# Few-key output products of two heads issued together in every second cycle, from three buffers

## The chip, the core and the metric

One core of one Trainium2 chip runs the whole program. The metric is the device time of one execution in microseconds (us); a comparison uses the median of several executions.

## The reference: what is computed

A decoder layer over x of 8 x 128 tokens with 512 features: a polynomial layer with a gated feed-forward part, then cross-attention of 32 heads, then a second gated feed-forward part, each followed by a layer norm. What matters here is the attention:

```python
h_q = (x @ w_q.T).reshape(b, lq, H, DH)                 # x is RMS-normed, H = 32, DH = 128
h_k = (key_value_states @ w_k.T).reshape(b, lk, H, DH)
h_v = (key_value_states @ w_v.T).reshape(b, lk, H, DH)
score = jnp.einsum('bqhd,bkhd->bhqk', h_q, h_k) + position_bias[None]
score = jax.nn.softmax(jnp.where(m, score, -jnp.inf), axis=-1)
attn = jnp.einsum('bhqk,bkhd->bqhd', score, h_v).reshape(b, lq, H * DH)
out = attn @ w_out.T
```

The mask m lets through at most the last 32 of the 128 keys of each batch element with these inputs.

## The kernel before, in words

The program is written out by hand for each engine, with semaphores between them; nothing is scheduled automatically. The batch is cut into two halves of four elements. A flag read at run time picks the attention path: with at most 32 keys in use per batch element the "few" path (`attention(True)`), and else a general one.

**Cycles.** The attention runs 64 cycles `n`, one for each pair of a half and a head. They come in four blocks of 16 (`BLOCK`): cycles 0 to 15 and 32 to 47 are "shared" (`shared(n)`): there the keys and values of a head are projected for both halves at once, and one half's are kept for the next block. Cycles 16 to 31 and 48 to 63 are "late": no values are projected, and the kept ones are used. Steps run ahead by different amounts: in cycle `n` TensorE issues

1. the query products of head n+6 (`queries`, L737),
2. in cycles 25 to 31 the keys of head n+7 (`keys`, by `passes`, L561),
3. the transpose of the probabilities of head n-1 (`turn`, L799),
4. the output products of head n-2 (`weigh`, L870),
5. in cycles 0 to 8 and 32 to 40 the keys of head n+7 (L561),
6. in shared cycles the values of head n (`values`, L561),
7. the rotated values of head n-1 (`outer`, L848: values times the head's piece of w_out),
8. in cycles with n % 4 of 1 and 2 one half of the scores of the next group of four heads (`group_scores`, L750 and L772).

**The output products.** On the few path `weigh(n)` multiplies, for each of the four batch elements `b` of the half, 32 rows of turned probabilities (`prob_t`) with 32 rows of rotated values (`u_sb`), and adds into `acc[b]`:

```python
rows = slice(b * FEW, (b + 1) * FEW)
mm = pe.matmul(acc[b][:], prob_t[par][rows, 0:P], u_sb[par][rows, :], start=begins, stop=ends,
```

Each of these four matmuls is issued by the hardware as two, so a head has eight. `prob_t` and `u_sb` have two buffers each (`par = n % 2`).

**The other engines.** In each cycle ScalarE copies what TensorE left in PSUM, in an order of its own that it keeps to: in shared cycles the queries (`t_ring`, L1192), the turned probabilities (`prob_t`, L1199), the kept half and the ring of keys (L1182, `k_ring`, L1185), the high part of the next head's value weights (`split_v(n+1)`, L1101, which waits for the load of `wv`), the values (L1215, `v_sb`, L1218), the rotated values (`u_sb`, L1225), the exponentials (L1206). In late cycles 16 to 24 and 48 to 56 `k_ring` comes first, right behind the last cycle's exponentials. VectorE does the masks, maxima, sums and divisions.

The waits that matter below:

- `values(n)` waits for `turned_ok` of head n-1: it writes the PSUM bank out of which ScalarE copies `prob_t`.
- `outer(n-1)` waits for `k_ok` of head n+7, for `u_ok` of head n-2 and for the values: it writes the PSUM bank that the keys and `u_sb` come out of.
- `turn(n-1)` waits for the division of VectorE and for `v_ok` of head n-1.
- SyncE issues the loads of a cycle in one row: `wq` and `wqi`, `wk`, `wo` (`load_o(n+2)`, L329), `wv` (`load_v(n+2)`, L323). `load_o` waits for the output products of the head that used the buffer four heads ago:

```python
if n >= WO_RING:
    sp.wait_ge(out_used, n - WO_RING + 1)
```

The main loop of TensorE, which sets the order, is in the function below.

Of the kernel before, what the change touches and what calls it, by code (L numbers as in the profile page):

```python
# [30 lines left out]
P = 128  # L31
# [3 lines left out]
U8 = mybir.dt.uint8  # L35
# [84 lines left out]
def decoder_kernel(nc, xT, ctxT, ctxF, x_tok, mask, consts, ad, a1, b1, ax, wqn, wvh, bx, bias, biasF, w3, out):  # L120
    with ExitStack() as ctx:
# [3 lines left out]
        def two(name, shape, dt=F32):  # L125
            return [sb(f"{name}{i}", shape, dt) for i in range(2)]
# [33 lines left out]
        wqi, wk, wo = two("wqi", [P, D]), two("wk", [P, D]), [sb(f"wo{i}", [P, D]) for i in range(WO_RING)]  # L160
        gated = sb("gated", [P, N])
        wk.append(gated)
        u_sb = two("u_sb", [P, D])

        hidden = [pair0[:, 0:N], pair0[:, N:]]
        delta, delta_kept = pair1[:, 0:N], pair1[:, N:]
# [10 lines left out]
        v_sb = two("v_sb", [P, N])  # L177
        score = [sb(f"score{i}", [P, HB, P]) for i in range(GH)]
        prob = two("prob", [P, HB, P])
        prob_t = two("prob_t", [P, N])  # L180
        bias_sb = two("bias_sb", [P, GH * P])

        piece_raw = [prob_t[0][:], prob_t[1][:], prob[0][:].rearrange("p b k -> p (b k)"), prob[1][:].rearrange("p b k -> p (b k)"),
                     v_sb[0][:], v_sb[1][:]]
        piece = [raw.bitcast(I32) for raw in piece_raw]
        mask_words = sb("mask_words", [P, BATCH, SEQ // 4], U32)
        mask_u8 = mask_words[:].bitcast(U8)
        mask_add = [sb(f"mask_add{j}", [P, BATCH, P], BF16) for j in range(GH)]
        few_add, key_scale = sb("few_add", [P, BATCH, FEW]), sb("key_scale", [P, 2])
        row_valid = sb("row_valid", [P, BATCH])  # L190
        neg_max = sb("neg_max", [P, HB])
        row_sum, row_inv = sb("row_sum", [P, HB]), sb("row_inv", [P, HB])
# [32 lines left out]
        wo_dma = [sem(f"wo_dma{i}") for i in range(WO_RING)]  # L225
        wk_hi_ok, wk_lo_ok, wv_hi_ok, wv_lo_ok = sem("wk_hi_ok"), sem("wk_lo_ok"), sem("wv_hi_ok"), sem("wv_lo_ok")
        kept_k_ok, kept_v_ok = sem("kept_k_ok"), sem("kept_v_ok")
        bias_dma = [sem("bias_dma0"), sem("bias_dma1")]
# [51 lines left out]
        def _(sp):  # L280
# [12 lines left out]

            def load_bias(g):

                if g >= 2:
                    sp.wait_ge(score_mm, (g - 1) * GH)
                sp.dma_start(bias_sb[g % 2][:], bias[head_of(g * GH) // GH]).then_inc(bias_dma[g % 2], 16)

            def load_q(n):  # L300

# [73 lines left out]

            sp.wait_ge(stage_lo_ok, staged(1))
            load_k(0)
            load_q(0)
            load_k(1)
            sp.wait_ge(a_lo_ok, A30)  # L380
# [1 line left out]
            load_q(1)  # L382
            for n in range(2):
                load_v(n)
                load_bias(n)
            load_o(0)
            load_k(2)

            for n in range(-LEAD_K, HN):
                if n < 0:  # L390
                    load_k(n + LEAD_K + WK_RING)
                if 2 <= n + LEAD_T + 2 < HN:
                    load_q(n + LEAD_T + 2)
                if n == -1:
                    for m in range(1, WO_RING):
                        load_o(m)
                if 0 <= n and WK_RING <= n + LEAD_K + WK_RING < HN:
                    load_k(n + LEAD_K + WK_RING)
                if WO_RING <= n + 2 < HN:
                    load_o(n + 2)  # L400
                if 2 <= n + 2 < HN:
                    load_v(n + 2)
                if n == 2 * BLOCK:
                    sp.wait_ge(few_lo_ok, 1)
                    load_a(A30, A30 % 2, w3[0][:, 0:2 * D])
                if n % GH == 1 and 2 <= n // GH + 2 < HALVES * GROUPS:
                    load_bias(n // GH + 2)
                if n == LOAD_30:
                    sp.wait_ge(t_mm, HN)
                    load_a(A30 + 1, (A30 + 1) % 2, w3[1][:, 0:2 * D])  # L410
                    load_b(T30, T30 % 2, w3[0][:, 2 * D:])
# [29 lines left out]
        def _(pool):  # L441
# [61 lines left out]


            load_stage(1, xT[1])
            pool.dma_start(mask_words[:], mask).then_inc(mask_dma, 16)
# [49 lines left out]
        def _(pe):  # L556
# [126 lines left out]
            def attention(few):  # L683
# [60 lines left out]
                def add_bias(n, g, j):  # L744

                    if few:
                        if g == 0:
                            pe.wait_ge(few_bias_ok, 2)
                        for k, rows in enumerate((few_bias_hi, few_bias_lo)):
                            pe.matmul(bank[2][:].rearrange("p (b k) -> p b k", b=HB), ident_r[:],  # L750
                                      rows[:, head_of(g * GH) // GH, :].unsqueeze(1).broadcast_to([P, HB, P]), start=(k == 0), stop=False,
                                      skip_group_check=True)
                    else:
                        pe.wait_ge(bias_dma[g % 2], 16 * (g // 2 + 1))
                        rows = bias_sb[g % 2][:].rearrange("p (h k) -> p h k", h=GH)
# [76 lines left out]
                def outer(n):  # L832


                    half, par, slot = half_of(n), n % 2, n % WO_RING
                    pe.wait_ge(v_ok, n + 1)
                    if n >= 1:
                        pe.wait_ge(u_ok, n)
                    pe.wait_ge(k_ok, min(n + LEAD_K + 2, HN))
                    pe.wait_ge(kept_k_ok, shared_count(min(n + LEAD_K + 1, HN - 1)))  # L840
                    if few:
                        pe.wait_ge(wo_dma[slot], 16 * (n // WO_RING + 1))
                        if shared(n):
                            few_values = v_sb[par][:, half * P:(half + 1) * P]
                        else:
                            pe.wait_ge(kept_v_ok, shared_count(n - BLOCK))
                            few_values = kept_v[n % BLOCK]
                        mm = pe.matmul(bank[1][:], few_values, wo[slot][:], start=True, stop=True)  # L848
                    else:
                        pe.wait_ge(turned_ok, n + 1)  # L850
                        for b in range(HB):
                            mm = pe.matmul(bank[1][:, b * P:(b + 1) * P], v_sb[par][:, b * P:(b + 1) * P],
                                           prob_t[par][:, b * P:(b + 1) * P], start=True, stop=True)
                    mm.then_inc(u_mm, 1)

                def weigh(n):


                    part = {0: 2, BLOCK: 3, 3 * BLOCK: 4}.get(n)
                    par, slot, begins, ends = n % 2, n % WO_RING, part is not None, n + 1 in ATTENDED.values()  # L860
                    pe.wait_ge(turned_ok, n + 1)
                    pe.wait_ge(u_ok, n + 1)
                    if not few:
# [25 lines left out]
                for n in range(-LEAD_K, HN + 1):  # L889
# [15 lines left out]
                        keys(n + LEAD_K)  # L905
                    if n >= 1:
                        turn(n - 1)
                    if n == HN:
                        weigh(n - 2)
                    if few and late:  # L910
                        values(n)
                    if 2 <= n < HN:
                        weigh(n - 2)
                    if not few and 0 <= n < HN and j < 2:
                        for m in range(n + 1, n + 2 + j):
# [27 lines left out]

                pe.wait_ge(added_ok, HN)
                up(A30 % 2, 0, HALVES * F1, last=True, into=bank[2])
                pe.wait_ge(u_ok, HN)
                weigh(HN - 1)


# [69 lines left out]
        def _(act):  # L1019
# [174 lines left out]
            def copy_turned(n):  # L1194

                act.wait_ge(turned_mm, n + 1)
                if n >= 2:
                    act.wait_ge(out_used, n - 1)
                act.activation(prob_t[n % 2][:], bank[3][:], ACT.Copy).then_inc(turned_ok, 1)  # L1199

            def exponentials(n):

# [17 lines left out]
            def copy_outer(n):  # L1220

                act.wait_ge(u_mm, n + 1)
                if n >= 2:
                    act.wait_ge(out_used, n - 1)
                act.activation(u_sb[n % 2][:], bank[1][:], ACT.Copy).then_inc(u_ok, 1)  # L1225

            for n in range(-LEAD_K, HN):
                late = n >= 0 and not shared(n)
# [88 lines left out]
        def _(dve):  # L1317
# [162 lines left out]
            for h in range(HALVES):  # L1480
# [63 lines left out]
                if h == 0:  # L1544


                    flag = many[:, BATCH + 1:BATCH + 2]
                    dve.wait_ge(many_ok, 3)
                    dve.tensor_scalar(key_scale[:, 0:1], flag, MASKED, None, ALU.mult).then_inc(key_scale_ok, 1)
                    dve.tensor_scalar(key_scale[:, 1:2], flag, -MASKED, MASKED, ALU.mult, ALU.add).then_inc(key_scale_ok, 1)  # L1550
                    dve.wait_ge(key_scale_ok, 2)
                    dve.tensor_scalar(few_add[:], mask_u8[:, :, SEQ - FEW:], key_scale[:, 1:2], None, ALU.mult).then_inc(key_scale_ok, 1)
                    for j in range(GH):
                        dve.tensor_scalar(mask_add[j][:], mask_u8, key_scale[:, 0:1], MASKED, ALU.mult, ALU.subtract).then_inc(key_scale_ok, 1)
                    dve.wait_ge(key_scale_ok, 3 + GH)
                    for j in range(GH):
                        own = mask_add[j][:, :, j:SEQ:GH]
                        dve.tensor_tensor(own, own, few_add[:], ALU.add).then_inc(mask_ok, 1)
# [226 lines left out]
```

## Time and profile before

| | us |
|---|---|
| three runs | 733.9, 734.25, 735.08 |
| median | 734.25 |
| span of the profiled execution | 734.8 |
| TensorE busy in the span | 711.3 (97%) |
| VectorE busy | 523.6 (71%) |
| ScalarE busy | 408.0 (56%) |

The profile gives for the profiled execution its span from the first to the last instruction, 734.8 us, which lies between the second and the third of the runs; the median of the runs is 0.55 us below it. The attention's cycles lie between about 250 and 604 us of the span. In a timeline a row is an engine's instruction or several alike in a row: its start, the time it took, the engine (PE is TensorE's matmul, PEld its weight load, ACT ScalarE, DVE VectorE, SPq the queue of SyncE), the line, what it writes and reads, how many, and in brackets the idle time before it with what ended it. The end of a matmul is modelled, so the distance from its start to the next start is the safer number.

### The profile page before, as it was taken

Reading aid. Unit: us, or ns where it says so; the run is one execution under the profiler, and the core shown is the slowest. Engines: PE = TensorE matmul, PEld = TensorE weight load, DVE = VectorE, ACT = ScalarE, POOL = GpSimd, SP = SyncE. Lnnn points to the kernel's source line nnn. Section 1 sums busy time; section 2 is a strip of 40 time slices with the busy share of each in tenths; the row PEclk is TensorE's granted clock in tenths of the full one; section 3 lists DMA queues with packets and bytes.
Section 4 is the critical chain, followed back from the end, with each engine's and each line's share of the span. In section 5 each row is a group of like instructions: output and inputs, shape, how many; then the busy total and the mean of one; then the engine's idle time right before and its main releaser. Section 6 shows DMA issues by size and latency. Waiting matters only on the chain.

```text
span 734.8 us, 12334 instructions
## 1 busy us (share of the span) xinstructions
PE 711.3 (97%) x4082; PEld 554.5 (75%) x4082; DVE 523.6 (71%) x848; ACT 408.0 (56%) x747; POOL 95.5 (13%) x88
## 2 busy tenths in 40 slices
PE   9999999999999999999999999999999999999993
PEld 6788888888888888777667778876766647888882
DVE  6656578567776775766987786586699958677765
ACT  6342332324345666766776676666668754454542
POOL 2000000056001900000000000000022002303703
PEclk9999999999999999999999999999999999999997
DMA  8456542346665756576998875677697523433541
GB/s 280 172 193 223 163 167 71 116 156 205 204 223 192 247 186 205 179 230 233 297 322 289 257 257 177 200 230 228 221 302 267 188 95 115 164 129 130 178 151 60
DMA packets 70681, 145.10 MB, mean 197 GB/s; under 512 B 7920, under 2 KB 8192, under 8 KB 69984
## 3 DMA queue, kind: packets, MB, share of 16 engines
q1 hardware_dynamic: 69200, 137.26, 56.4%
q0 software_dynamic: 1200, 6.70, 2.4%
q8 instruction: 33, 0.54, 0.3%
q10 hardware_dynamic: 224, 0.39, 0.2%
q14 instruction: 24, 0.20, 0.1%
HBM read 142.23 MB, written 2.10 MB: 196 GB/s over the span
## 4 chain that ended last, share of the span: by engine, by line
PE 85%; DVE 6%; DMA 3%; issue 2%; ACT 2%; POOL 1%; SPq 0%; ACTq 0%; DVEq 0%; POOLq 0%
PE bank L561 39%; PE acc L561 17%; PE acc L870 7%; PE bank L772 7%; PE bank L737 6%; PE bank L848 6%; DMA wv<-wvh 1%; DMA a_raw<-a 1%; PE bank L750 1%; PE bank L594 1%; DMA b_raw<-b 1%; DVE score L1579 1%; DVE neg_max L1585 1%; DVE row_sum L1593 1%; PE bank L799 1%
## 5 line engine op out<-in xcount | busy, mean ns | idle before, releaser
L1320 DVE TENSOR_TENSOR a_lo<-a_raw,a_hi 128x1024 fp32r<-128x1024 f32 (+3 forms) x47 | 58.0, 1235 | 79.0 <-ACT a_hi L1032 71.5
L561 PE MATMUL bank<-feat_hi,a_hi 128*128 128x512 f32 x260 | 101.8, 392 | 0.2 <-DVE a_lo L1320 0.2
L561 PE MATMUL bank<-feat_lo,a_hi 128*128 128x512 f32 x260 | 101.2, 389 | 0.0
L561 PE MATMUL acc<-b_hi,tile_hi 128*128 128x512 f32 x224 | 87.9, 392 | 1.6 <-DVE tile_lo L1320 1.6
L561 PE MATMUL acc<-b_hi,tile_lo 128*128 128x512 f32 x224 | 87.2, 389 | 0.0
L870 PE MATMUL acc<-u_sb,prob_t 32*128 32x512 f32 x512 | 73.1, 639 | 1.6 <-ACT u_sb L1225 1.5
L1049 ACT ACTIVATE tile_hi<-pair 128x512 fp32r<-128x512 f32 x54 | 33.9, 629 | 69.5 <-DVE pair L1382 40.6
L772 PEld LDWEIGHTS bank<-t_ring,xn 128*128 128x128 f32 x512 | 62.1, 192 | 8.5 <-issue 7.2
L461 POOL TENSOR_SCALAR scale<-moments 128x4 f32<-128x4 f32 (+1 forms) x9 | 2.6, 287 | 504.5 <-DVEq L1455 504.3
L561 PE MATMUL bank<-feat_hi,a_lo 128*128 128x512 f32 x172 | 67.0, 389 | 0.0
L1192 ACT ACTIVATE t_ring<-bank 128x512 f32<-128x512 f32 x64 | 38.2, 596 | 50.7 <-PE bank L737 50.4
L772 PE MATMUL bank<-t_ring,xn 128*128 128x128 f32 x512 | 62.3, 275 | 0.0
L1593 DVE TENSOR_REDUCE row_sum<-prob 128x4 f32<-128x512 f32 x64 | 43.7, 683 | 25.9 <-ACT prob L1206 24.6
L561 PEld LDWEIGHTS bank<-feat_hi,a_hi 128*128 128x128 f32 x260 | 48.8, 188 | 11.4 <-DVE a_lo L1320 1.2
L561 PEld LDWEIGHTS bank<-feat_lo,a_hi 128*128 128x128 f32 x260 | 48.8, 188 | 9.9
L561 PE MATMUL acc<-b_lo,tile_hi 128*128 128x512 f32 x136 | 52.9, 389 | 0.0
L561 PEld LDWEIGHTS acc<-b_hi,tile_hi 128*128 128x128 f32 x224 | 42.0, 188 | 12.4 <-issue 1.7
L1058 ACT ACTIVATE gated<-bank 128x512 f32<-128x512 f32 x20 | 12.0, 598 | 68.1 <-PE bank L561 68.1
L1039 ACT ACTIVATE b_hi<-b_raw 128x512 fp32r<-128x512 f32 x56 | 34.8, 623 | 26.4 <-PE acc L561 20.9
L1320 DVE TENSOR_TENSOR b_lo<-b_raw,b_hi 128x512 fp32r<-128x512 f32 x56 | 38.9, 695 | 14.6 <-ACT b_hi L1039 14.6
L561 PEld LDWEIGHTS acc<-b_hi,tile_lo 128*128 128x128 f32 x224 | 42.1, 188 | 8.6
L1320 DVE TENSOR_TENSOR b_lo<-wv,b_hi 128x512 fp32r<-128x512 f32 x32 | 22.2, 693 | 33.5 <-ACT b_hi L1101 33.3
(160 smaller groups left out, 1681.7 us busy)
## 6 DMA issues: line engine op xcount, KB each, us to landing
wq<-wqn SPq DMA_DIRECT2D x64, 256.0 KB, 3.1
wqi<-ax SPq DMA_DIRECT2D x64, 256.0 KB, 3.8
wv<-wvh SPq DMA_DIRECT2D x64, 256.0 KB, 4.2
wo<-bx SPq DMA_DIRECT2D x64, 256.0 KB, 4.2
a_raw<-w SPq DMA_DIRECT2D x22, 512.0 KB, 3.9
wk<-ax SPq DMA_DIRECT2D x43, 256.0 KB, 3.8
a_raw<-a SPq DMA_DIRECT2D x21, 512.0 KB, 5.5
b_raw<-b SPq DMA_DIRECT2D x34, 256.0 KB, 2.7
```

The lines of the kernel that those rows point to most:

```text
L561: mm = pe.matmul(out_ap, w, x, start=start and k == 0, stop=stop and k == len(products) - 1, skip_group_check=True)
L594: mm = pe.transpose(bank_[:, t * P:(t + 1) * P], src[:, t, c * P:(c + 1) * P], ident)
L737: mm = pe.matmul(bank[0][:, c * P:(c + 1) * P], wq[par][:, c * P:(c + 1) * P], few_keys, start=True, stop=True)
L772: mm = pe.matmul(bank[2][:, b * P:(b + 1) * P].rearrange("p (k h) -> p h k", h=GH), xn[half][:, c, b * SEQ:(b + 1) * SEQ], t_ring[g % 2][: ...
L848: mm = pe.matmul(bank[1][:], few_values, wo[slot][:], start=True, stop=True)
L870: mm = pe.matmul(acc[b][:], prob_t[par][rows, 0:P], u_sb[par][rows, :], start=begins, stop=ends, skip_group_check=True)
L1039: act.activation(b_hi[par][:], b_raw[par][:], ACT.Copy).then_inc(b_hi_ok, 1)
L1049: act.activation(tile_hi[par][:], src, ACT.Copy).then_inc(tile_hi_ok, 1)
L1058: act.activation(gated[:], bank[0][:], ACT.Silu).then_inc(silu_ok, 1)
L1192: act.activation(t_ring[n // GH % 2][:, n % GH].rearrange("p c b k -> p (c b k)"), bank[0][:], ACT.Copy).then_inc(t_ok, 1)
L1320: return dve.tensor_tensor(out_ap, whole, high, ALU.subtract)
L1593: dve.tensor_reduce(row_sum[:], prob[n % 2][:], AX_X, ALU.add).then_inc(sum_ok, 1)
```

## The change

On the few path the output products are no longer issued in each cycle. In an odd cycle `n` from 3 on TensorE issues those of heads n-3 and n-2, one behind the other; an even cycle issues none. The last two heads follow together behind the last block's first `up`. `u_sb` and `prob_t` get a third buffer each. To make room, the bias has one buffer where it had two, and the words of the mask and `few_add` lie in the first buffer of `wqi`, whose first load therefore waits for the mask. On ScalarE and VectorE no instruction is added, removed or moved.

```diff
+U_RING = 3
...
-        u_sb = two("u_sb", [P, D])
+        u_sb = [sb(f"u_sb{i}", [P, D]) for i in range(U_RING)]
...
-        prob_t = two("prob_t", [P, N])
-        bias_sb = two("bias_sb", [P, GH * P])
+        prob_t = [sb(f"prob_t{i}", [P, N]) for i in range(U_RING)]
+        bias_sb = sb("bias_sb", [P, GH * P])
...
-        mask_words = sb("mask_words", [P, BATCH, SEQ // 4], U32)
-        mask_u8 = mask_words[:].bitcast(U8)
+        mask_words = wqi[0][:, 0:BATCH * SEQ // 4].bitcast(U32).rearrange("p (b k) -> p b k", b=BATCH)
+        mask_u8 = mask_words.bitcast(U8)
...
-                if g >= 2:
-                    sp.wait_ge(score_mm, (g - 1) * GH)
-                sp.dma_start(bias_sb[g % 2][:], bias[head_of(g * GH) // GH]).then_inc(bias_dma[g % 2], 16)
+                if g >= 1:
+                    sp.wait_ge(score_mm, g * GH)
+                    sp.wait_ge(bias_dma, 16 * g)
+                sp.dma_start(bias_sb[:], bias[head_of(g * GH) // GH]).then_inc(bias_dma, 16)
...
             load_k(0)
+            sp.wait_ge(mask_ok, GH + 1)
             load_q(0)
...
-                if n % GH == 1 and 2 <= n // GH + 2 < HALVES * GROUPS:
-                    load_bias(n // GH + 2)
+                if n % GH == 1 and 0 <= n // GH and n // GH + 1 < HALVES * GROUPS:
+                    load_bias(n // GH + 1)
...
                 def weigh(n):
...
-                    par, slot, begins, ends = n % 2, n % WO_RING, part is not None, n + 1 in ATTENDED.values()
+                    par, slot, begins, ends = n % U_RING, n % WO_RING, part is not None, n + 1 in ATTENDED.values()
...
                         turn(n - 1)
-                    if n == HN:
+                    if not few and n == HN:
                         weigh(n - 2)
                     if few and late:
                         values(n)
-                    if 2 <= n < HN:
+                    if few and 3 <= n and n % 2 == 1:
+                        weigh(n - 3)
+                        weigh(n - 2)
+                    if not few and 2 <= n < HN:
                         weigh(n - 2)
...
                 up(A30 % 2, 0, HALVES * F1, last=True, into=bank[2])
-                pe.wait_ge(u_ok, HN)
+                if few:
+                    weigh(HN - 2)
                 weigh(HN - 1)
...
                 act.wait_ge(turned_mm, n + 1)
-                if n >= 2:
-                    act.wait_ge(out_used, n - 1)
-                act.activation(prob_t[n % 2][:], bank[3][:], ACT.Copy).then_inc(turned_ok, 1)
+                if n >= U_RING:
+                    act.wait_ge(out_used, n - U_RING + 1)
+                act.activation(prob_t[n % U_RING][:], bank[3][:], ACT.Copy).then_inc(turned_ok, 1)
...
                 act.wait_ge(u_mm, n + 1)
-                if n >= 2:
-                    act.wait_ge(out_used, n - 1)
-                act.activation(u_sb[n % 2][:], bank[1][:], ACT.Copy).then_inc(u_ok, 1)
+                if n >= U_RING:
+                    act.wait_ge(out_used, n - U_RING + 1)
+                act.activation(u_sb[n % U_RING][:], bank[1][:], ACT.Copy).then_inc(u_ok, 1)
```

Two places of TensorE's order show what moves. The first is cycle 12, a shared one, behind the rotated values of cycle 11. The `kept_v` and `k_ring` copies and the loads are on other engines and stay. Before (names: `bank<-a_raw,wq` are the queries, `bank<-ident_r,prob` the turn, `acc<-u_sb,prob_t` the output products, `bank<-a_hi,b_hi` the first of twelve value products):

```order
L848 MATMUL bank<-wo,v_sb 128x512 [waits kept_k_ok,k_ok,wo_dma2,u_ok,v_ok]
L737 MATMUL bank<-a_raw,wq 128x128 [waits t_ok,kept_k_ok,wq_dma0,k_ok]
L737 MATMUL bank<-a_raw,wq 128x128 x3
L799 MATMUL bank<-ident_r,prob 128x128 [waits kept_v_ok,v_ok,prob_ok]
L870 MATMUL acc<-u_sb,prob_t 128x512 [waits u_ok,turned_ok]
L870 MATMUL acc<-u_sb,prob_t 128x512 x3
L561 MATMUL bank<-a_hi,b_hi 128x256 [waits k_ok,kept_k_ok,wv_lo_ok,turned_ok,wv_dma0]
```

and with the change (the lines are those of the changed program, where `weigh` issues at L874, `values` at L565 and `outer` at L852):

```order
L852 MATMUL bank<-wo,v_sb 128x512 [waits kept_k_ok,k_ok,wo_dma2,u_ok,v_ok]
L741 MATMUL bank<-a_raw,wq 128x128 [waits t_ok,kept_k_ok,wq_dma0,k_ok]
L741 MATMUL bank<-a_raw,wq 128x128 x3
L803 MATMUL bank<-ident_r,prob 128x128 [waits kept_v_ok,v_ok,prob_ok]
L565 MATMUL bank<-a_hi,b_hi 128x256 [waits k_ok,kept_k_ok,wv_lo_ok,turned_ok,wv_dma0]
```

The output products are gone from between the turn and the values; the values still wait for `turned_ok`, the copy of what the turn just left.

The second place is TensorE in the late cycles 20 and 21. Before:

```order
L737 MATMUL bank<-b_raw,wq 128x128 [waits t_ok,kept_k_ok,wq_dma0,k_ok]
L737 MATMUL bank<-b_raw,wq 128x128 x3
L799 MATMUL bank<-ident_r,prob 128x128 [waits k_ok,kept_k_ok,kept_v_ok,v_ok,prob_ok]
L870 MATMUL acc<-u_sb,prob_t 128x512 [waits u_ok,turned_ok]
L870 MATMUL acc<-u_sb,prob_t 128x512 x3
L848 MATMUL bank<-wo,kept_v 128x512 [waits kept_k_ok,wo_dma3,k_ok,kept_v_ok,u_ok,v_ok]
L737 MATMUL bank<-b_raw,wq 128x128 [waits t_ok,kept_k_ok,wq_dma1,k_ok]
L737 MATMUL bank<-b_raw,wq 128x128 x3
L799 MATMUL bank<-ident_r,prob 128x128 [waits k_ok,kept_k_ok,kept_v_ok,v_ok,prob_ok]
L870 MATMUL acc<-u_sb,prob_t 128x512 [waits u_ok,turned_ok]
L870 MATMUL acc<-u_sb,prob_t 128x512 x3
L848 MATMUL bank<-wo,kept_v 128x512 [waits kept_k_ok,wo_dma0,k_ok,kept_v_ok,u_ok,v_ok]
```

With the change:

```order
L741 MATMUL bank<-b_raw,wq 128x128 [waits t_ok,kept_k_ok,wq_dma0,k_ok]
L741 MATMUL bank<-b_raw,wq 128x128 x3
L803 MATMUL bank<-ident_r,prob 128x128 [waits k_ok,kept_k_ok,kept_v_ok,v_ok,prob_ok]
L852 MATMUL bank<-wo,kept_v 128x512 [waits kept_k_ok,wo_dma3,k_ok,kept_v_ok,u_ok,v_ok]
L741 MATMUL bank<-b_raw,wq 128x128 [waits t_ok,kept_k_ok,wq_dma1,k_ok]
L741 MATMUL bank<-b_raw,wq 128x128 x3
L803 MATMUL bank<-ident_r,prob 128x128 [waits k_ok,kept_k_ok,kept_v_ok,v_ok,prob_ok]
L874 MATMUL acc<-u_sb,prob_t 128x512 [waits u_ok,turned_ok]
L874 MATMUL acc<-u_sb,prob_t 128x512 x3
L874 MATMUL acc<-u_sb,prob_t 128x512 [waits u_ok,turned_ok]
L874 MATMUL acc<-u_sb,prob_t 128x512 x3
L852 MATMUL bank<-wo,kept_v 128x512 [waits kept_k_ok,wo_dma0,k_ok,kept_v_ok,u_ok,v_ok]
```

In the even cycle the rotated values (`bank<-wo,kept_v`) follow the turn directly, with the wait for `k_ok` that they had; the odd cycle has both heads' output products.

## Rows read from the trace of the kernel before

**Rows 1.** The page, costliest groups: TensorE's output products.

```profile
L870 PE MATMUL acc<-u_sb,prob_t 32*128 32x512 f32 x512 | 73.1, 639 | 1.6 <-ACT u_sb L1225 1.5
```

**Rows 2.** Windows, stretches of shared and late cycles: busy time by engine, clock, DMA.

```profile
304.00:350.00 46.00, 45.10 (x322) 34.31 (x320) 29.80 (x51) 31.45 (x65) 0.00 (x0) 1.00 0.70 223
350.00:387.00 37.00, 36.69 (x242) 24.13 (x242) 32.61 (x57) 28.81 (x57) 0.00 (x0) 1.00 0.92 311
```

**Rows 3.** Timeline of TensorE and its weight loads, cycle 6.

```profile
286.79 0.39 PE L737 MATMUL bank<-k_ring,wq 128*128 128x128 f32 x2
287.01 0.28 PE L799 MATMUL bank<-ident_r,prob 128*128 128x128 f32 x1
287.22 0.31 PEld L870 LDWEIGHTS acc<-u_sb,prob_t 32*128 32x128 f32 x8
287.22 1.14 PE L870 MATMUL acc<-u_sb,prob_t 32*128 32x512 f32 x8
288.29 0.39 PE L561 MATMUL bank<-a_hi,wk_hi 128*128 128x256 f32 x1
288.51 0.28 PE L561 MATMUL bank<-a_lo,wk_hi 128*128 128x256 f32 x1
288.63 0.28 PE L561 MATMUL bank<-a_hi,wk_lo 128*128 128x256 f32 x1
...
291.26 1.02 PE L848 MATMUL bank<-wo,v_sb 128*128 128x512 f32 x2
292.12 0.27 PE L772 MATMUL bank<-t_ring,xn 128*128 128x128 f32 x1
```

**Rows 4.** Timeline of TensorE and ScalarE, cycle 11.

```profile
322.10 0.28 PE L799 MATMUL bank<-ident_r,prob 128*128 128x128 f32 x1
323.48 0.36 PE L561 MATMUL bank<-a_hi,b_hi 128*128 128x256 f32 x1
...
322.79 0.59 ACT L1199 ACTIVATE prob_t<-bank 128x512 f32<-128x512 f32 x1
323.74 0.64 ACT L1101 ACTIVATE b_hi<-wv 128x512 fp32r<-128x512 f32 x1
325.19 0.28 ACT L1215 ACTIVATE kept_v<-bank 128x128 f32<-128x128 f32 x1 [0.80 <-PE bank L561]
325.36 0.59 ACT L1218 ACTIVATE v_sb<-bank 128x512 f32<-128x512 f32 x1
```

**Rows 5.** SyncE's load of wv of head 12; landings of 315 to 330 us; cycle 12's turn.

```profile
318.75 0.33 SPq L323 DMA_DIRECT2D wv<-wvh  x1
...
wqi<-ax SPq DMA_DIRECT2D x3, 256.0 KB, 3.2
wv<-wvh SPq DMA_DIRECT2D x3, 256.0 KB, 4.2
...
326.74 0.28 PE L799 MATMUL bank<-ident_r,prob 128*128 128x128 f32 x1
```

**Rows 6.** Timeline of TensorE and ScalarE, cycle 20.

```profile
366.58 0.28 PE L799 MATMUL bank<-ident_r,prob 128*128 128x128 f32 x1
367.86 1.12 PE L848 MATMUL bank<-wo,kept_v 128*128 128x512 f32 x2
...
366.90 0.59 ACT L1185 ACTIVATE k_ring<-bank 128x512 f32<-128x512 f32 x1
```

**Rows 7.** Timeline of TensorE and ScalarE, cycles 52 and 53.

```profile
550.75 1.10 PE L848 MATMUL bank<-wo,kept_v 128*128 128x512 f32 x2 [1.61 <-issue]
553.04 0.39 PE L799 MATMUL bank<-ident_r,prob 128*128 128x128 f32 x1 [0.30 <-DVE prob L1597]
...
549.97 0.58 ACT L1185 ACTIVATE k_ring<-bank 128x512 f32<-128x512 f32 x1
```

**Rows 8.** Timeline of TensorE and ScalarE, cycle 26.

```profile
396.36 1.12 PE L848 MATMUL bank<-wo,kept_v 128*128 128x512 f32 x2
...
395.45 0.59 ACT L1185 ACTIVATE k_ring<-bank 128x512 f32<-128x512 f32 x1
```

More of the change, by code:

```diff
@@ L185, in decoder_kernel @@
         piece = [raw.bitcast(I32) for raw in piece_raw]
-        mask_words = sb("mask_words", [P, BATCH, SEQ // 4], U32)
-        mask_u8 = mask_words[:].bitcast(U8)
+        mask_words = wqi[0][:, 0:BATCH * SEQ // 4].bitcast(U32).rearrange("p (b k) -> p b k", b=BATCH)
+        mask_u8 = mask_words.bitcast(U8)
         mask_add = [sb(f"mask_add{j}", [P, BATCH, P], BF16) for j in range(GH)]
-        few_add, key_scale = sb("few_add", [P, BATCH, FEW]), sb("key_scale", [P, 2])
+        few_add = wqi[0][:, BATCH * SEQ // 4:].rearrange("p (b k) -> p b k", b=BATCH)
+        key_scale = sb("key_scale", [P, 2])
         row_valid = sb("row_valid", [P, BATCH])
@@ L227, in decoder_kernel @@
         kept_k_ok, kept_v_ok = sem("kept_k_ok"), sem("kept_v_ok")
-        bias_dma = [sem("bias_dma0"), sem("bias_dma1")]
+        bias_dma = sem("bias_dma")
         const_dma, mask_dma, resid_dma, out_dma = sem("const_dma"), sem("mask_dma"), sem("resid_dma"), sem("out_dma")
@@ L384, in _ @@
                 load_v(n)
-                load_bias(n)
+            load_bias(0)
             load_o(0)
@@ L505, in _ @@
             load_stage(1, xT[1])
-            pool.dma_start(mask_words[:], mask).then_inc(mask_dma, 16)
+            pool.dma_start(mask_words, mask).then_inc(mask_dma, 16)
             pool.dma_start(ad_sb[:], ad).then_inc(mask_dma, 16)
@@ L753, in add_bias @@
                     else:
-                        pe.wait_ge(bias_dma[g % 2], 16 * (g // 2 + 1))
-                        rows = bias_sb[g % 2][:].rearrange("p (h k) -> p h k", h=GH)
+                        pe.wait_ge(bias_dma, 16 * (g + 1))
+                        rows = bias_sb[:].rearrange("p (h k) -> p h k", h=GH)
                         rows = rows[:, j, :].unsqueeze(1).broadcast_to([P, HB, SEQ])
@@ L852, in outer @@
                             mm = pe.matmul(bank[1][:, b * P:(b + 1) * P], v_sb[par][:, b * P:(b + 1) * P],
-                                           prob_t[par][:, b * P:(b + 1) * P], start=True, stop=True)
+                                           prob_t[n % U_RING][:, b * P:(b + 1) * P], start=True, stop=True)
                     mm.then_inc(u_mm, 1)
@@ L1551, in _ @@
                     dve.wait_ge(key_scale_ok, 2)
-                    dve.tensor_scalar(few_add[:], mask_u8[:, :, SEQ - FEW:], key_scale[:, 1:2], None, ALU.mult).then_inc(key_scale_ok, 1)
+                    dve.tensor_scalar(few_add, mask_u8[:, :, SEQ - FEW:], key_scale[:, 1:2], None, ALU.mult).then_inc(key_scale_ok, 1)
                     for j in range(GH):
@@ L1557, in _ @@
                         own = mask_add[j][:, :, j:SEQ:GH]
-                        dve.tensor_tensor(own, own, few_add[:], ALU.add).then_inc(mask_ok, 1)
+                        dve.tensor_tensor(own, own, few_add, ALU.add).then_inc(mask_ok, 1)
                     step1(F1 - 1, F1 - 1)
```

## Prediction

> **What bounds the kernel now.** I read the page first (span 734.8 us, in the table above). The few path is taken, since the output products use 32 rows each; all 64 heads keep TensorE busy 73.1 us [rows 1]. Then the windows, by stretch: TensorE is busy 45.1 of 46 us in shared cycles and 36.7 of 37 in late ones, at a granted clock of 1.00, its level of 2.4 GHz [rows 2]. That says TensorE sets the pace, so I first priced the products on it; then I followed, in the timelines, what TensorE's next step waits for once the products no longer stand ahead of it. The reader should see that "busy" hides this: matmul records overlap, so a wait of some 100 ns leaves no hole.
>
> **What a head's output products cost.** In cycle 6 the turn starts at 287.01, the eight matmuls at 287.22, the keys at 288.29, and the keys' second matmul 0.22 behind their first, where two in the middle of the keys lie 0.12 apart (288.51 to 288.63) [rows 3]. Matmuls of the turn's width follow each other by 0.11 (two from 286.79 to 287.01), so without the products the keys would start 0.11 behind the turn. With those 0.10 that the first keys matmul would not lose, a removal gives 1.28 - 0.11 + 0.10 = **1.27 us where nothing else holds the next step**. A head that is added behind another pays no second entry and exit. Its price lies between two rows: a lone head's 288.29 - 287.22 = 1.07, and 292.12 - 291.26 = 0.86 for two 512-column matmuls in which the second weight load is hidden [rows 3]. I take **0.86**: all eight weight loads are recorded from 287.22 to 287.53, so the second four load while the first four stream. On TensorE alone 32 pairs would save 32 x (1.27 - 0.86) = 13.1 us.
>
> A rule speaks against the 0.86, and I set it apart. The Trainium skill, "TensorE: Matmul & The Clock Gate", section "The mechanism" of Part 3, has a weight load overlap a running matmul only when its row group differs; the second head uses the first one's row groups. By that rule the price would be 1.07; the eight loads within 0.31 us in [rows 3] speak against it, and no row here has two heads in a row.
>
> **Where the removed products covered a wait.** An even cycle loses its products, an odd one gets a second head's. I go through the cycles by what stands behind the turn.
>
> *Keys behind the turn (cycles 2 to 9, 32 to 40).* Keys take some 1.5 us (288.29 to values) and cover the copy of `prob_t`, so cycles 2, 4, 6, 8, 34, 36, 38, 40 give 8 x 1.27 = 10.2. The eight odd ones (3 to 9, 33 to 39) cost 8 x 0.86 = 6.9. Cycle 32 I count at 0: ScalarE begins it with a wait for the load of `wv`, which now comes a cycle later. Sum: **-3.3**.
>
> *Values behind the turn (10 to 15, 41 to 47).* In cycle 11 `prob_t` is copied from 322.79 to 323.38 and the values start at 323.48: they wait already, and the products lie within that wait (the turn starts at 322.10) [rows 4]. So the six even cycles give nothing. In an odd one the path becomes 0.21 + 1.07 + 0.86 = 2.14 from turn to values, where it was 1.38: +0.76. Four of the seven are like that, 3.0; in 13, 41 and 45 the values now wait longer, and I count half, 1.1. Sum: +4.1.
>
> The loads add to it. `load_o(n+2)` in an even cycle waits for products that now end in the middle of cycle n+1, and `wv` stands behind it in SyncE's row. For head 12: the first head of cycle 11 is done at 322.10 + 0.21 + 1.07 = 323.4, `wo` leaves at 323.5, `wv` at some 324.0 (0.5 is my allowance for the issue ahead of it), where it left at 318.75. As second of a burst I give it the 3.2 us of `wqi`, which also goes second, rather than the median 4.2 of `wv` [rows 5]. It lands at 327.2. ScalarE then has the high part, the kept half and the values to copy: starts 0.1, 0.5 and 0.17 apart, the last one 0.59 long [rows 4], so the values are out at 328.6 and the turn of cycle 12 starts at 328.65, and not at 326.74 + 0.76 = 327.5 [rows 5]: +1.15. Head 44 is the same place: +1.15 again. Elsewhere scores or keys cover it. Against this, 13 and 45 no longer meet their late load of before; I give that 0.5. Sum of these cycles: 4.1 + 2.3 - 0.5 = **+5.9**.
>
> *Rotated values behind the turn (late cycles 16 to 31).* They need `k_ring`. In cycle 20 it is out at 367.49 and the rotated values start at 367.86, 0.37 later [rows 6]; in cycle 52, where they wait for it, they start 0.20 after it (550.55 to 550.75) [rows 7]. So an even cycle without scores behind it gives only 0.17, with 0.03 of a shorter first matmul 0.2: three of them (16, 20, 24). In cycles 26, 28 and 30 the keys stand ahead of the turn, `k_ring` ends at 396.04, the rotated values start at 396.36 [rows 8]: 0.15 each. In 18 and 22 scores ran before and `k_ring` is long out: 1.27 each. Together -3.6; the eight odd cycles cost 8 x 0.86 = 6.9. Sum: **+3.3**.
>
> *The last block and the end (48 to 64).* Up to cycle 53 VectorE's chain comes last: the rotated values of 52 wait 1.61 us behind it and the turn of 53 waits for its division [rows 7]. So nothing counts before that. Behind it seven second heads cost 7 x 0.86 = 6.0, and the removals of 54 and 58 (1.27), 56 (0.2), 60 and 62 (about 1.0, as `u_sb` or the division then comes last) and 64 (1.07) give 5.8. Sum: **+0.2**.
>
> *At nothing:* the single bias buffer (the few path reads no `bias_sb`, and its load waits for scores done a group earlier); the mask in `wqi` (VectorE makes it in the first half of layer one, SyncE reaches the first load of `wqi` behind the second; if that cover were gone, one load would wait); the third buffers (no instruction more; the copies' new waits are for products at least a cycle old). Loads of `wq` in late cycles leave about 2 us later, too, behind `wo`; DMA is busy 0.92 there [rows 2], so of these one or two may add up to 1 us, which is in the range.
>
> **Sum.** -3.3 + 5.9 + 3.3 + 0.2 = +6.1 us on the profiled execution: 734.8 + 6.1 = 740.9, and 734.25 + 6.1 = 740.35 against the median of the runs, 0.55 below that span. I forecast **740.3 us**. Bounds of this case: with loads landing at once (no 2.3) 738.1; with 4.2 us for `wv`, each of the two places 1.0 longer and four more of that kind (heads 4, 8, 36, 40) at about 0.5, 744.4.
>
> **Rivals.**
> 1. *The waits move with the shorter cycle.* If ScalarE's copies come earlier when TensorE is ahead, the cover was not needed. What I charge: six even cycles at 1.27 among the values, six at 1.1 among the rotated values, cycle 32, and 2.3 of loads: 7.6 + 6.6 + 1.3 + 2.3 = 17.8. Half of that gone gives 740.3 - 8.9 = 731.4 us, all of it 722.5; from a third gone it is faster than before. For it: TensorE's 97% and the 13.1 us that drains cost. Against it: the values start 0.10 behind `prob_t` already, and that copy stands behind TensorE's own turn. Chance 0.19 for faster.
> 2. *The two cancel.* A third of the waits gone: 734.3 us. Chance 0.09.
> 3. *The second head hides no load.* Then it pays 1.07, not 0.86: 31 times 0.21 is 6.5, and 746.8 us. The waves of four start 0.53 apart in a lone head (half of 1.07), which streaming and a load after it would give as well as streaming and a final drain. Against it stand the early load records. By the page's rule above, this is what would happen. Chance 0.14.
> 4. *The path isn't taken*, and nothing changes: excluded, since the 32-row tiles are in the trace [rows 1].
>
> **How the numbers follow.** Slower by the forecast's mechanism 0.58 (738.1 to 744.4), rival 3 0.14, rival 2 0.09, rival 1 0.19. Faster by over 0.2% (1.5 us, about what a measurement of this kernel can tell) 0.19, within 0.09, slower 0.58 + 0.14 = 0.72. The range takes the forecast's bounds, rival 2, the near half of rival 1 and some of rival 3: 731.5 to 745.5.
>
> **What would show it.** In the changed profile: in even cycles 10 to 14 and 42 to 46 the values still start some 1.4 us behind the turn; in odd ones the pair takes about 1.93 from its start to the next step (2.14 would be rival 3); in late even cycles the rotated values start 0.2 behind `k_ring`; the idle time of the high part of `wv` that the DMA ended grows, at heads 12 and 44 above all; output products' busy time falls from 73.1 to about 64 us (32 pairs of 2.0). The forecast is wrong if even cycles 10 to 14 shrink by about a microsecond, or if the span falls below 733.

## The result: 755.7 us, slower by 2.9%

The changed kernel takes 755.73 us (median of five runs, 753.35 to 758.04) against 734.25 us: a ratio of 1.0289, 95% interval 1.0272 to 1.0305. The forecast was 740.3 us, at most 745.5. The sign was right; the size was off by 15 us, and the range did not hold it.

One thing about the yardstick first. With these runs comes the span of each, and the time is 1.8 us above it (757.42 us for the span of 755.6). The profiled execution of the kernel before, with its span of 734.8, thus stands for some 736.6 us, 2.3 above the median, and not between two of the runs. The spans of other runs of that kernel lie near 733.

The profile after, first as windows over the same stretches as [rows 2]:

```profile
304.00:350.00 46.00, 40.65 (x285) 31.48 (x287) 26.00 (x45) 27.78 (x57) 0.00 (x0) 0.96 0.55 184
350.00:387.00 37.00, 34.72 (x241) 24.00 (x238) 30.76 (x54) 25.95 (x51) 0.00 (x0) 1.00 0.88 299
```

TensorE was busy 45.1 of 46 us; now it is 40.65, at a mean clock of 0.96. The shorter work on TensorE does not explain the 0.96: in the first experiment below, which issues the same products in the same order, the same stretch has a clock of 1.00. The group of output products, which answers to [rows 1]:

```profile
L874 PE MATMUL acc<-u_sb,prob_t 32*128 32x512 f32 x512 | 67.0, 639 | 0.8 <-DMA wv<-wvh 0.8
```

73.1 us have become 67.0; the forecast had about 64. What waits, by the waits view (engine, what it was to write, what it waited for: total us, times, longest), in the kernel before:

```profile
ACT b_hi L1101 <- DMA wv<-wvh: 5.3, 5, 2.1
...
SPq L329 <- PE acc L870: 25.9, 16, 4.2
```

and after:

```profile
ACT b_hi L1109 <- DMA wv<-wvh: 23.0, 14, 3.4
...
SPq L332 <- PE acc L874: 158.8, 30, 7.7
```

SyncE now stands 158.8 us in front of `wo`, waiting for output products, and ScalarE 23.0 us in front of `wv`. Cycle 12 shows how one leads to the other, in a timeline of SyncE, ScalarE and TensorE:

```profile
323.17 0.33 SPq L332 DMA_DIRECT2D wo<-bx  x1
323.60 0.38 SPq L326 DMA_DIRECT2D wv<-wvh  x1
324.02 0.44 SPq L307 DMA_DIRECT2D wq<-wqn  x1
324.50 0.43 SPq L310 DMA_DIRECT2D wqi<-ax  x1
325.03 0.38 SPq L319 DMA_DIRECT2D wk<-ax  x1
325.45 0.43 SPq L332 DMA_DIRECT2D wo<-bx  x1
325.98 0.38 SPq L326 DMA_DIRECT2D wv<-wvh  x1
...
326.53 0.63 ACT L1109 ACTIVATE b_hi<-wv 128x512 fp32r<-128x512 f32 x1 [3.00 <-DMA wv<-wvh]
327.23 0.59 ACT L1226 ACTIVATE v_sb<-bank 128x512 f32<-128x512 f32 x1
328.70 0.61 ACT L1200 ACTIVATE t_ring<-bank 128x512 f32<-128x512 f32 x1
329.18 0.62 ACT L1207 ACTIVATE prob_t<-bank 128x512 f32<-128x512 f32 x1
...
327.92 0.36 PE L803 MATMUL bank<-ident_r,prob 128*128 128x128 f32 x1 [0.58 <-ACT v_sb L1226]
329.90 0.55 PE L565 MATMUL bank<-a_hi,b_hi 128*128 128x256 f32 x1 [1.62 <-ACT prob_t L1207]
332.60 1.25 PE L852 MATMUL bank<-wo,v_sb 128*128 128x512 f32 x2
```

`wo` of head 12 leaves when the first head of the pair in cycle 11 is done, and seven loads leave behind each other. ScalarE, idle for 3.00 us, gets `wv` at 326.53; everything in its row is late from there. The turn of cycle 12 waits 0.58 for the values, and the copy of its result starts 1.26 behind it (327.92 to 329.18), where cycle 11 of before had 0.69 [rows 4]. The values wait 1.62. Then they run at half the clock, as the windows over them show:

```profile
329.90:332.60 2.70, 2.70 (x13) 2.70 (x14) 2.67 (x6) 1.02 (x2) 0.00 (x0) 0.50 0.82 306
```

2.70 us to the rotated values, where the same twelve matmuls of the change's cycle 11 take 1.52 (323.90 to 325.42).

The turn starts of all cycles tell where the time went: the length of a stretch is the distance between the first turns of it and of the next (`e1` is the first experiment below, with `wv` and `wo` out of each other's way).

(The forecast's 0.5 for cycles 13 and 45 is taken half in each of their stretches.)

| cycles | before | change | difference | e1 | difference | forecast without loads |
|---|---|---|---|---|---|---|
| 2 to 9 | 56.66 | 57.09 | +0.43 | 56.00 | -0.66 | -1.64 |
| 10 to 15 | 34.26 | 38.72 | +4.46 | 36.06 | +1.80 | +1.6 |
| 16 to 31 | 77.23 | 81.48 | +4.25 | 80.71 | +3.48 | +3.3 |
| 32 to 40 | 62.02 | 61.60 | -0.42 | 59.69 | -2.33 | -1.64 |
| 41 to 47 | 41.96 | 46.98 | +5.02 | 43.70 | +1.74 | +2.0 |
| 48 to the last turn | 65.37 | 73.47 | +8.10 | 66.91 | +1.54 | +0.2 |

The difference of the change is 21.84 us over these, that of e1 5.57; by the medians they are 21.5 and 6.4.

### The profile page after: what moved, and what is told of

The parts are those of the page before. It is cut to its first block, busy times and chain, and to the rows that moved or that the text cites. A ratio compares the mean times of both kernels' runs of the same rounds, so it can differ in the third digit from the quotient of the medians.

```text
span 755.6 us, 12347 instructions
## 1 busy us (share of the span) xinstructions
PE 709.6 (94%) x4082; PEld 561.1 (74%) x4082; DVE 522.3 (69%) x848; ACT 407.2 (54%) x747; POOL 97.0 (13%) x88
## 4 chain that ended last, share of the span: by engine, by line
PE 86%; DMA 5%; issue 3%; ACT 2%; DVE 1%; SPq 1%; POOL 1%; ACTq 0%; DVEq 0%; POOLq 0%
PE bank L565 37%; PE acc L565 17%; PE acc L874 8%; PE bank L776 7%; PE bank L741 7%; PE bank L852 7%; DMA wv<-wvh 3%; DMA b_raw<-b 1%; PE bank L803 1%; PE bank L754 1%; PE bank L598 1%; DMA a_raw<-a 1%; POOL resid L538 1%; ACT t_ring L1200 0%; SPq L332 0%
## 5 line engine op out<-in xcount | busy, mean ns | idle before, releaser
L565 PE MATMUL bank<-feat_hi,a_hi 128*128 128x512 f32 x260 | 101.8, 391 | 0.1
L565 PE MATMUL bank<-feat_lo,a_hi 128*128 128x512 f32 x260 | 101.2, 389 | 0.0
L565 PE MATMUL acc<-b_hi,tile_hi 128*128 128x512 f32 x224 | 87.9, 392 | 2.0 <-DVE tile_lo L1328 2.0
L565 PE MATMUL acc<-b_hi,tile_lo 128*128 128x512 f32 x224 | 87.2, 389 | 0.0
L874 PE MATMUL acc<-u_sb,prob_t 32*128 32x512 f32 x512 | 67.0, 639 | 0.8 <-DMA wv<-wvh 0.8
L565 PE MATMUL bank<-feat_hi,a_lo 128*128 128x512 f32 x172 | 67.0, 389 | 0.0
L565 PEld LDWEIGHTS bank<-feat_hi,a_hi 128*128 128x128 f32 x260 | 48.8, 188 | 11.3 <-DVE a_lo L1328 1.2
L565 PEld LDWEIGHTS bank<-feat_lo,a_hi 128*128 128x128 f32 x260 | 48.8, 188 | 10.0
L565 PE MATMUL acc<-b_lo,tile_hi 128*128 128x512 f32 x136 | 52.9, 389 | 0.0
L1233 ACT ACTIVATE u_sb<-bank 128x512 f32<-128x512 f32 x64 | 38.5, 602 | 24.8 <-PE bank L852 22.9
L565 PEld LDWEIGHTS acc<-b_hi,tile_hi 128*128 128x128 f32 x224 | 42.0, 188 | 12.9 <-DVE b_lo L1328 1.8
```

What stands on the lines that cost most here:

```text
L565: mm = pe.matmul(out_ap, w, x, start=start and k == 0, stop=stop and k == len(products) - 1, skip_group_check=True)
L1233: act.activation(u_sb[n % U_RING][:], bank[1][:], ACT.Copy).then_inc(u_ok, 1)
```

## The experiments

Theory L: the late loads cost the time; `wo` of an even head waits for a product of the next cycle, `wv`, `wq`, `wqi` and `wk` stand behind it in SyncE's row. Theory P: the pair itself does. Theory E: one of the smaller edits.

**e1: the pairs, with the loads out of the way.**

```diff
-                if WO_RING <= n + 2 < HN:
-                    load_o(n + 2)
                 if 2 <= n + 2 < HN:
                     load_v(n + 2)
+                if n % 2 == 1:
+                    for m in (n + 1, n + 2):
+                        if WO_RING <= m < HN:
+                            load_o(m)
```

> The pairs stay as in the change; SyncE's row alone is reordered: wv goes ahead of wo, and the wo of an even head, which waits for the first head of the next cycle's pair, is issued in that next odd cycle, as the last of its row. Theory L (the even heads' wo holds wv and the next cycle's wq, wqi and wk back; ScalarE then waits for wv, TensorE stands idle and its clock falls to 1.2 GHz): most of the 21.5 us goes, and what stays are the terms of the forecast without its loads, so 738 us (736 to 741), with the granted clock 1.00 from 250 to 640 us and ScalarE's wait for wv at about 5 us where it is 23. Theory P (the pair itself, twice the products in one cycle, holds ScalarE and TensorE up): above 750 us, as the change.

740.91 us, ratio 1.0103 (1.0083 to 1.0122). The pairs and all other edits are in it: 14.8 of the 21.5 us come from the order of SyncE's row. In the profiled execution the granted clock is 1.00 in every 2 us from 250 to 640 us, ScalarE's wait for `wv` 0.7 us. One of the four runs took 744.11 us at a mean clock of 0.991, the others 740.67 to 741.09 at 0.994 to 0.996. Cycle 12 in its timeline, turn and values:

```profile
325.54 0.28 PE L805 MATMUL bank<-ident_r,prob 128*128 128x128 f32 x1
327.04 0.36 PE L567 MATMUL bank<-a_hi,b_hi 128*128 128x256 f32 x1 [1.22 <-issue]
```

1.50 from turn to values, where the change has 1.98; the cycle is 4.75 us long, as before.

**e2: the smaller edits alone**, with the products in the order of before:

```diff
-                    if few and 3 <= n and n % 2 == 1:
-                        weigh(n - 3)
-                        weigh(n - 2)
-                    if not few and 2 <= n < HN:
+                    if 2 <= n < HN:
                         weigh(n - 2)
...
```

> The order of the output products and of all loads is that of the kernel before; the third buffers, the single bias buffer and the mask in wqi stay. Theories L and P: 734 us, within 1 us of the kernel before. Theory E (the other edits cost: the bias load or the first wqi waits, or the copies' waits): 740 us or more, with idle time of TensorE in front of a wait that the kernel before does not have.

734.5 us, 1.0002 (0.9993 to 1.0011): theory E falls. Third buffers, one bias buffer and the mask in `wqi` cost nothing that these runs can tell.

**e4: no pair, only the late `wo`.**

```diff
                 if n >= WO_RING:
-                    sp.wait_ge(out_used, n - WO_RING + 1)
+                    sp.wait_ge(out_used, n - WO_RING + 1 + (n + 1) % 2)
```

> The kernel before, with nothing paired: only the wo of an even head waits for one head more, so that it leaves about a cycle later, as in the change. Theory L: the late loads alone cost 10 to 18 us, so 744 to 752 us, with ScalarE's wait for wv at 20 us where it was 5.3, and the granted clock below 1.00 in some stretches. Theory P: 734 to 737 us.

755.72 us, 1.0296 (1.027 to 1.0323), above what theory L expected and as slow as the whole change. One number in one wait is enough for as much. The equal total is in part chance, as the places differ: cycles 2 to 9 are 3.04 and 32 to 40 are 2.81 us longer here than before, where the late loads cost the change 1.09 and 1.91 (its difference from e1 in the table). Its waits view:

```profile
ACT b_hi L1101 <- DMA wv<-wvh: 33.9, 21, 4.2
...
SPq L329 <- PE acc L870: 157.0, 30, 7.5
```

SyncE's wait is that of the change. That this run is slower than 734 + 14.8 shows that the terms do not simply add; that a pair makes the odd cycle 0.86 us longer, and so gives a late load as much more time, would fit, but was not tried alone.

**e6: which load.** The change, with `wv` ahead of a `wo` that still waits:

```diff
-                if WO_RING <= n + 2 < HN:
-                    load_o(n + 2)
                 if 2 <= n + 2 < HN:
                     load_v(n + 2)
+                if WO_RING <= n + 2 < HN:
+                    load_o(n + 2)
```

> The change, with wv issued ahead of wo; wo still waits for the next cycle's pair in the even cycle, so wq, wqi and wk stay behind it. It tells apart which held load costs. If wv does (through ScalarE's queue): cycles 8 to 15, 32, 43 and 44 lose some 8.8 us against the change, and what wq costs stays (cycles 20, 53 to 57 and 63: 6 us), so 747 us (744 to 750). If wv alone carries all of it: 741. If wq, wqi and wk carry it: 752 or more.

742.18 us, 1.01 (1.0085 to 1.0116). Swapping two loads gives back 13.5 of 14.8 us: the place of `wv` behind `wo` carries nearly all, though the other loads stay behind `wo`. ScalarE's wait for `wv` is 5.8 us, while SyncE still stands 116.3 us in front of `wo`:

```profile
ACT b_hi L1109 <- DMA wv<-wvh: 5.8, 7, 1.8
...
SPq L332 <- PE acc L874: 116.3, 30, 6.6
```

So it is not the length of SyncE's wait that costs, but what stands behind it.

I had expected 747, with a part left in late cycles, which project no values.

**e9: the swap for projected values alone.**

```diff
+                freed = 2 <= n + 2 < HN and shared(n + 2)
+                if freed:
+                    load_v(n + 2)
                 if WO_RING <= n + 2 < HN:
                     load_o(n + 2)
-                if 2 <= n + 2 < HN:
+                if not freed and 2 <= n + 2 < HN:
```

> The change, with wv ahead of wo only for the heads whose values are projected (0 to 15 and 32 to 47). Of the 15 us between the change and the run with free loads, cycles 9, 11, 12, 32, 43 and 44 hold 1.03, 0.74, 1.90, 1.8, 1.15 and 2.1, together 8.7, and late cycles the rest. So 747 us (746 to 749). If the stalls of late cycles follow from those of shared ones: 742, as with wv ahead in all cycles.

747.53 us, 1.018 (1.0142 to 1.0218). The median is the expected one by luck: two of the four runs took 744.8 and 745.46, two 749.6 and 750.22, and none lies between 746 and 749. The 742 of the other case is outside the interval. The cycles of its profile (the run of 745.46) say more: the stretches that project values are 8.5 us shorter than in the change, where 8.7 was expected. Against e1, 4.4 us stay, mostly in the late cycles 20 (0.75), 53 (0.86, behind a fall of the clock) and 56 (1.83). In 20 and 56 the order of `wv` and `wo` matters although the few path projects no values there.

**e8: the late cycles' `wv` made small.**

```diff
-                sp.dma_start(wv[n % 2][:], wvh[head_of(n)]).then_inc(wv_dma[n % 2], 16)
+                few_only = not shared(n) and n < HN - 2
+                cols = 8 if few_only else D
+                sp.dma_start(wv[n % 2][:, 0:cols], wvh[head_of(n)][:, 0:cols]).then_inc(wv_dma[n % 2], 16)
```

> The change, but of the wv loads of heads 16 to 31 and 48 to 61 only 8 of 512 columns are moved; the few path does not read these (the general path, which is not taken here, would). Order and waits of SyncE's row stay. Theory: in late cycles what is late is wq and wqi, which stand behind wo and this wv in the burst that a released wo lets go; then cycles 20, 53, 56 and 57 (0.75, 1.13, 2.37 and 0.62 us over the run with free loads) shorten, and those of shared cycles and of the last two heads stay: 751 us (750 to 752.5). If only the order counts and not the bytes ahead: 755, as the change.

753.2 us, 1.024 (1.0216 to 1.0265, that is 750.6 to 754.2 us): inconclusive, since the interval reaches from the expected 751 nearly to 755. In its profile cycles 20, 53, 56 and 57 are shorter than in the change by 0.31, 1.20, 1.82 and 0.62, where 0.75, 1.13, 2.37 and 0.62 were expected, but cycle 52 is 1.25 longer. So 52 and 53 gain nothing together (12.50 us against 12.46): the clock falls behind the same wait of TensorE in both runs, only earlier here (0.50 from 562 to 564 us, in cycle 52). Cycle 56 supports the theory, cycle 53 does not. A late cycle where the mechanism can be read is 56 of the change, in a timeline of SyncE and TensorE:

```profile
579.78 0.33 SPq L332 DMA_DIRECT2D wo<-bx  x1
580.21 0.38 SPq L326 DMA_DIRECT2D wv<-wvh  x1
580.63 0.44 SPq L307 DMA_DIRECT2D wq<-wqn  x1
581.12 0.43 SPq L310 DMA_DIRECT2D wqi<-ax  x1
...
583.49 1.10 PE L852 MATMUL bank<-wo,kept_v 128*128 128x512 f32 x2 [0.84 <-issue]
585.84 0.55 PE L741 MATMUL bank<-b_raw,wq 128*128 128x128 f32 x1 [1.25 <-issue]
```

The queries of the last two heads wait for `wqi` too, in the code; here it leaves at 581.12, third behind `wo`, and TensorE starts the queries 4.72 later, 2.35 behind the rotated values, where 0.96 is usual in late cycles. By the trace it took 4.5 us to land, at 585.64, so TensorE starts 0.20 behind it. Cycle 20 is alike with `wq`: it leaves at 369.22, third in its burst, lands at 373.60, and the queries start at 373.69. The last two heads wait for `wv` too, in the code, and in cycles 62 and 63 of the change TensorE's waits end with that load:

```profile
610.51 1.10 PE L852 MATMUL bank<-wo,kept_v 128*128 128x512 f32 x2 [1.05 <-DMA wv<-wvh]
...
613.13 3.57 PE L874 MATMUL acc<-u_sb,prob_t 32*128 32x512 f32 x16 [0.80 <-DMA wv<-wvh]
```

**e5: the same swap in the kernel before.**

```diff
-                if WO_RING <= n + 2 < HN:
-                    load_o(n + 2)
                 if 2 <= n + 2 < HN:
                     load_v(n + 2)
+                if WO_RING <= n + 2 < HN:
+                    load_o(n + 2)
```

> The kernel before, with wv issued ahead of wo in SyncE's row and nothing else changed. Theory L: the kernel before has a small share of the same wait (ScalarE waits 5.3 us for wv, TensorE's cycles 13, 44 and 45 are 0.39, 0.64 and 0.47 longer than where wv comes earlier), so 732.8 us (732 to 733.8). Theory P: no difference, 734.3.

734.46 us, 0.9996 (0.9987 to 1.0005): a miss. In its profile cycles 13, 44 and 45 are shorter by 0.39, 0.63 and 0.47 as expected, but the time does not show it. In e2, whose loads are in the order of before, 44 and 45 are 0.63 and 0.16 shorter as well, without the swap. So it seems that the profiled execution of the kernel before had stalls on `wv` that other executions have less of.

**e3 and e7: pairs where they pay.**

```diff
+PAIRS = (3, 5, 7, 9, 35, 37, 39, 41)
...
-                    if few and 3 <= n and n % 2 == 1:
+                    if few and n in PAIRS:
                         weigh(n - 3)
-                        weigh(n - 2)
-                    if not few and 2 <= n < HN:
+                    if 2 <= n < HN and not (few and n + 1 in PAIRS):
                         weigh(n - 2)
...
```

> Pairs only where keys stand behind the turn of the cycle that loses its products: in cycles 3, 5, 7, 9, 35, 37, 39 and 41; in all others one head a cycle. wo of an even head is issued behind wv in the cycle of the pair. By the forecast's own price each removal is worth 1.27 us and each second head 0.86: 8 x 0.41 = 3.3 us, so 731 us (730.4 to 732.5), of which cycle 41 may give back less. Theory P: 734 us or more, since the pair itself holds the cycle up.

731.79 us, 0.9966 (0.9954 to 0.9978). Here the price of the forecast is seen alone: cycles 2 and 6 shrink by 1.27, 3 and 5 grow by 0.85 and 0.86. Cycle 8, where the transposes of a block's input wait for a copy of ScalarE, shrinks by 0.32 alone.

For e7 the list is the one that its expectation names, with `wv` ahead of `wo` in every cycle.

> Pairs in cycles 3, 5, 7, 19, 23, 35, 37, 39, 41, 51, 59 and 61 alone, wv ahead of wo in every cycle, wo of an even head that waits for a pair issued in the pair's cycle. From the run with eight pairs (731.8), by the cycles of the two runs before: the pair of 8 and 9 out, worth 0.54; those of 18/19, 22/23, 50/51, 58/59 and 60/61 in, worth 0.49, 0.41, 0.48, 0.36 and 0.55. Sum 2.8, so 729.0 us (728 to 730.5). If the pairs of late cycles or the end meet another wait: 731 to 732.

729.76 us, 0.9931 (0.9917 to 0.9945), faster than both kernels. It is 0.8 us short of the expectation; 0.5 of it is the pair of 50 and 51, which gives nothing: cycle 50 shrinks by 1.34, and 51 and 52 grow by 0.97 and 0.39.

## Why the prediction was right and where it was wrong

**Right, by its own steps.** A second head costs 0.86: in cycle 21 of the change the rotated values start 2.14 behind the turn, in 21 of before 1.28. So rival 3 falls. In cycle 3 of the change, in a timeline of TensorE and its weight loads:

```profile
264.76 0.28 PE L803 MATMUL bank<-ident_r,prob 128*128 128x128 f32 x1
264.97 0.31 PEld L874 LDWEIGHTS acc<-u_sb,prob_t 32*128 32x128 f32 x8
264.97 2.00 PE L874 MATMUL acc<-u_sb,prob_t 32*128 32x512 f32 x16
265.50 0.20 PEld L874 LDWEIGHTS acc<-u_sb,prob_t 32*128 32x128 f32 x4 [0.22 <-issue]
265.93 0.20 PEld L874 LDWEIGHTS acc<-u_sb,prob_t 32*128 32x128 f32 x4 [0.22 <-issue]
...
266.90 0.39 PE L565 MATMUL bank<-a_hi,wk_hi 128*128 128x256 f32 x1
```

Sixteen matmuls take 1.93 to the keys, 0.86 more than the eight of [rows 3], and the weights of the next four load while four run. This speaks against the rule of the Trainium skill's page "TensorE: Matmul & The Clock Gate" (Part 3, "The mechanism") that was set against the 0.86: the row groups are the same, and nothing is lost. In e1, whose clock does not fall, the products are busy 64.0 us, as forecast. A removal gives 1.27 in cycles 2 and 6. It gives nothing in 10, 14, 42 and 46, where the values still wait for `prob_t`, in cycle 10:

```profile
315.34 0.28 PE L803 MATMUL bank<-ident_r,prob 128*128 128x128 f32 x1
316.72 0.36 PE L565 MATMUL bank<-a_hi,b_hi 128*128 128x256 f32 x1 [1.11 <-issue]
```

1.38, as in cycle 11 of before [rows 4]. In late even cycles the rotated values start 0.21 behind `k_ring`, as forecast. So rival 1 falls too: the waits did not move with the shorter cycles. All of these terms stand together in e1, by the table: 5.57 us where their sum was 3.8 (6.4 by the medians; the profiled execution of before was a long one), most of the rest in cycle 8 (0.32 instead of 1.27), against 0.73 that cycle 32 gave, and in the last block, where cycle 62 gave nothing instead of 1.0 and cycle 53 paid 0.65 that I had not counted.

**Wrong: the step "The loads add to it".** It found the mechanism, the place and nearly the moment: `wv` of head 12 was to leave at 324.0 and land at 327.2; it left at 323.60 and ScalarE took it at 326.53. But it priced the whole of it at 2.3 us, two places of 1.15, and wrote "Elsewhere scores or keys cover it". By e1 it is 14.8 us. Three things were missing.

- *What stands behind the late copy on ScalarE.* I stopped at the values and the turn of cycle 12. ScalarE's copy of that turn is late as well, and the clock fell: against e1, cycle 11 is 0.74 longer and cycle 12 1.90, together 2.6 where I had 1.15. Cycles 43 and 44 cost 1.15 and 2.11.
- *The other places.* Cycles 9 and 32 cost 1.03 and 1.82; scores and keys did not cover them. In late cycles, which I gave one or two microseconds in the range alone, 20, 53, 56, 57 and 63 are 0.75, 1.13, 2.37, 0.62 and 2.45 longer than in e1; of these 53 is the clock alone (below).
- *The clock.* No row of before shows half a clock between 250 and 640 us, and no case of mine had it. In the change five stretches run at it, around 331, 522, 566, 587 and 615 us.

**How much is waiting and how much clock.** The profiles of the change and of e1 allow an estimate. As windows from the turn of cycle 2 to the last:

```profile
258.25:617.59 359.34, 331.04 (x2296) 249.20 (x2295) 255.12 (x439) 232.80 (x471) 10.67 (x8) 0.98 0.67 222
...
257.70:600.77 343.07, 321.89 (x2296) 244.35 (x2295) 255.94 (x439) 232.49 (x471) 10.34 (x8) 1.00 0.71 232
```

The change is 16.3 us longer there. TensorE's idle time grows by 7.1 (28.3 against 21.2), and its busy time by 9.1 with the same 2296 matmuls. The five stretches at half the clock explain some 8.5 of that: in windows of 2 us each stretch lacks 1.7 us of full clock (2 us at 0.50 lack 1 us). So the clock is about half of the difference, in these two executions. Cycle 52 shows it alone. TensorE waits there in the change and in e1 alike, in front of the rotated values:

```profile
563.74 1.10 PE L852 MATMUL bank<-wo,kept_v 128*128 128x512 f32 x2 [2.42 <-issue]
...
553.48 1.10 PE L854 MATMUL bank<-wo,kept_v 128*128 128x512 f32 x2 [2.48 <-issue]
```

Behind it the change runs at half the clock and e1 does not: cycles 52 and 53 take 12.46 us and 11.39. TensorE's waits in the two cycles are no longer than in e1 (2.42 us against 2.78), so the 1.1 us are the clock's. The five runs of the change, from 753.35 us at a mean clock of 0.991 to 758.04 at 0.985, differ in the same sense, but do not separate the two.

**Open:** why the clock falls behind that wait in some executions and not in others, and so how much of the clock's share belongs to the late loads.

## What to carry to other kernels

When a change lets a product come later, look for the queue that waits for it, and count every transfer behind that wait as late by a cycle: here a `wo` that in the change still landed 5.7 us or more before its first use, for every even head, held back a `wv` that had 1.3 to spare in the kernel before (head 12) and left 4.85 later. Reordering the two gives back nearly the whole cost of the late loads. A late transfer is priced through to the end: the copies behind it on its engine, what waits for these, and TensorE's clock; two places worked out with care are no estimate for some thirty loads. Batching the work paid only in the cycles in which TensorE's next step did not have to wait (e7, 0.7% faster); where the removed work lay in a wait, the second half of the pair is pure cost.

## What the hardware showed unexpectedly

- TensorE's clock falls to its lower level (0.50, 1.2 GHz) in the middle of an attention that is else busy: in cycle 12 of the change after idle times of 0.58 and 1.62 us with a single matmul of 0.36 between them; the products of a pair in cycle 63 then take 3.50 us and not 1.93. The Trainium skill, "TensorE: Matmul & The Clock Gate", section "HAM oscillation — how this bites in real kernels", tells the same of kernels that wait for loads between bursts of matmuls: the next burst starts cold. In e1 TensorE waits 1.22 us in cycle 12, and the clock stays.
- The same wait does not always end in the same clock: behind an idle time of 2.4 to 2.5 us in cycle 52 the clock fell in the change, e8 and e9 (2.42, 2.50 and 2.43), and stayed at 1.00 in e1 and e6 (2.48 and 2.52). The fall cost some 1.1 us (cycles 52 and 53 of the change against e1).
- The runs of the change lie 4.7 us apart and follow their mean clock; those of e7 lie 0.7 apart, at 0.992 to 0.996, and do not follow it. The mean also counts stretches outside the attention (0.88 from 700 to 735 us in the kernel before), so it is a sign of lost time and no measure of it.
